# Local attention over 32 tokens: a new instruction order, one 128x128 product for v, and twelve small DMAs a unit

**Trace summary.** One profiled execution on the slowest core, in us unless ns is written; L12 is line 12 of the kernel. 1 busy time (PEld: TensorE's weight loads), 2 busy tenths in 40 slices (PEclk: granted clock), 3 DMA queues, 4 the chain that ended last, 5 costly groups with the idle time before them and its releaser, 6 DMA issues. The chain is left out here.

```text
span 5528.4 us, 198470 instructions
## 1 busy us (share of the span) xinstructions
PE 4928.1 (89%) x79698; PEld 3197.8 (58%) x79698; DVE 3654.9 (66%) x5907; ACT 3446.4 (62%) x7842; POOL 2985.0 (54%) x3701
## 2 busy tenths in 40 slices
PE   3888879998999889988999899988999868798898
PEld 1333356664666556664666566664666533575675
DVE  2777667764777467764777377755777344794893
ACT  3566757763777467764777377754777333673673
POOL 0000058872888268853888178854888000682880
PEclk7899999999999999999999899999999978999999
DMA  2100021110111011111111011110111000110111
GB/s 88 36 25 25 8 71 38 39 34 27 39 38 38 28 33 39 38 29 33 38 38 39 23 37 38 39 39 21 38 39 38 32 9 6 57 34 18 33 34 39
DMA packets 166644, 192.35 MB, mean 35 GB/s; under 512 B 49711, under 2 KB 119244, under 8 KB 164172
## 3 DMA queue, kind: packets, MB, share of 16 engines
q1 hardware_dynamic: 165708, 179.41, 12.1%
HBM read 44.87 MB, written 8.39 MB: 10 GB/s over the span
## 5 line engine op out<-in xcount | busy, mean ns | idle before, releaser
L790 POOL TENSOR_TENSOR arena<-arena 128x1024 f32<-128x1024 f32 x384 | 905.5, 2358 | 617.3 <-DVE arena L724 363.1
L708 ACT ACTIVATE arena<-psum 64x256 f32<-64x256 f32 x1536 | 580.3, 378 | 403.6 <-PE psum L626 390.3
L548 PE MATMUL psum<-arena 128*128 128x512 f32 x1536 | 747.9, 610 | 75.0 <-ACT arena L653 51.6
L796 POOL TENSOR_TENSOR arena<-arena,att_rinv 128x1024 f32<-128x1024 f32 x384 | 730.8, 1903 | 30.0
L439 POOL TENSOR_TENSOR arena<-arena,att_scale_qk 128x352 f32<-128x352 f32 x80 | 71.1, 928 | 1229.9 <-PEq L2125 595.6
L739 DVE TENSOR_REDUCE att_mx<-psum 128x8 f32<-128x512 f32 x384 | 265.4, 691 | 645.7 <-PE psum L589 645.7
L720 DVE TENSOR_TENSOR arena<-psum,arena 128x1024 f32<-128x1024 f32 x384 | 466.0, 1213 | 101.0 <-ACT arena L659 100.5
L626 PEld LDWEIGHTS psum<-arena 64*64 64x64 f32 x24576 | 399.5, 136 | 157.9 <-issue 157.7
L724 DVE TENSOR_TENSOR arena<-psum,arena 128x512 f32<-128x512 f32 x768 | 489.8, 678 | 0.0
L342 PE MATMUL psum<-hn,ffn_w 128*114 (+3 forms) x972 | 450.8, 615 | 32.0 <-ACT L360 32.0
L635 PE MATMUL psum<-arena 128*128 128x128 f32 x3072 | 459.9, 294 | 19.9 <-ACT arena L708 19.9
(11 more groups left out here) (207 smaller groups left out, 10443.2 us busy)
## 6 DMA issues: line engine op xcount, KB each, us to landing
arena<-arena SPq DMA_DIRECT2D x768, 64.0 KB
arena<-arena SPq DMA_DIRECT2D x1536, 32.0 KB
arena<-arena SPq DMA_DIRECT2D x128, 128.0 KB, 2.3
arena<-parts SPq DMA_DIRECT2D x384, 32.0 KB
arena<-in_L_wqkv SPq DMA_DIRECT2D x7, 1536.0 KB, 7.3
xres<-xa SPq DMA_DIRECT2D x32, 256.0 KB, 2.3
parts<-arena SPq DMA_DIRECT2D x16, 384.0 KB, 2.9
arena<-in_L_wo SPq DMA_DIRECT2D x7, 512.0 KB, 7.2
```

What stands on the lines that cost most here:

```text
L548: mm = nc.tensor.matmul(ps[:, side, :], s.h[:, tile % NT, :], att.wqkv[:, at:at + GW], start=True, stop=True, skip_group_check=True)
L708: ins = nc.scalar.activation(dst, src, ACT.Copy)
L790: nc.gpsimd.tensor_tensor(flat(s.qkr[:, n % 2, :, :]), flat(s.cos[:, :, :]), flat(s.sin[:, :, :]), ALU.add).then_inc(s.s_rotated, 1)
L796: nc.gpsimd.tensor_tensor(qk, qk, s.rinv[:, :].unsqueeze(2).to_broadcast([P, 2 * GH, HD]), ALU.mult).then_inc(s.s_normalised, 1)
```

**Old kernel.**

| | us |
|---|---|
| median of 3 runs (lowest, highest) | 5531.16 (5525.19, 5540.85) |
| the profiled execution, its span in the trace | 5530.2, 5528.4 |
| TensorE matmul busy (share of the span) | 4928.1 (89%) |
| VectorE busy | 3654.9 (66%) |
| ScalarE busy | 3446.4 (62%) |
| GpSimd busy | 2985.0 (54%) |
| TensorE busy in the stretch from 760 to 1160 us, inside the attention | 391.04 of 400.00, granted clock 1.00 |

**Reference program.**

```python
q, k, v = jnp.split(x @ Wqkv, 3, -1)          # then split into 16 heads of 64
q, k = l2norm(q) * qs, l2norm(k) * ksc        # then the rotary tables on both
bk2, bv2 = look(bk), look(bv)                 # 32 keys of the block before + 32 of the own block
sim = jnp.einsum('bhwie,bhwje->bhwij', bq, bk2) * 8.0
sim = jnp.where(mask, -jnp.finfo(sim.dtype).max, sim)
out = jnp.einsum('bhwij,bhwje->bhwie', jax.nn.softmax(sim, -1), bv2)
x = out_of_all_heads @ Wo + x
```

**Modification.** The change gives every engine a new order of its steps, and lets TensorE work on units up to four behind instead of three. The copies of q and k out of PSUM become two steps. v is one product of 128 rows and lands in token order (`vn`). The arrangement by halves of the head pairs, which the four products made before, is now made by DMA together with the moved copy: twelve DMAs a unit in place of six, which fill `vt` and `vs`, both in two buffers.

```diff
@@ -454,7 +454,8 @@
         sb, sem = m.sb, m.sem
         top = att.tables_end
         self.kt, top = m.carve(top, [P, 3 * 1024])
-        self.vt, top = m.carve(top, [P, self.U, 2, 4, HD])
+        self.vn, top = m.carve(top, [P, self.U, 2, 4, HD])
+        self.vt, top = m.carve(top, [P, 2, 2, 4, HD])
         self.vs, top = m.carve(top, [P, 2, 2, 4, HD])
         self.h, at = m.carve(0, [P, self.NT, P])
         self.sq, at = m.carve(at, [P, 2 * GW])
@@ -508,7 +509,7 @@
         U, G, NT, NB = self.U, self.G, self.NT, self.BLOCKS
         UNITS = SEQS * TILES * G
         H2 = HD // 2
-        SHIFTS = 16 * 6
+        SHIFTS = 16 * 12
         ps = m.psum
         p_qk, p_v, p_qt, p_kt, p_et = ps[:, 0:2, :], ps[:, 2, :], ps[:, 3, :], ps[:, 4, :], ps[:, 7, :]
         p_wo = ps[:, 3, 0:P]
@@ -553,7 +554,7 @@
 
             done(pe, s.s_q_copied, n - 1)
             done(pe, s.s_k_copied, n - 1)
-            done(pe, s.s_output_added, n - 3)
+            done(pe, s.s_output_added, n - 4)
             for side, bank in ((0, p_qt), (1, p_kt)):
                 for c in range(4):
                     mm = nc.tensor.transpose(bank[:, c * P:(c + 1) * P], s.qkr[:, n % 2, side, c * P:(c + 1) * P], m.ident[:, :])
@@ -602,16 +603,11 @@
             tile, g = split(n)
 
             done(pe, s.s_v_copied, n - 1)
-            for b in range(2):
-                for p in range(2):
-                    at = (2 * G + g) * GW + p * GW // 2
-                    mm = nc.tensor.matmul(ps[HD * p:HD * (p + 1), 2, b * GW // 2:(b + 1) * GW // 2], s.h[:, tile % NT, HD * b:HD * (b + 1)],
-                                          att.wqkv[:, at:at + GW // 2], start=True, stop=True, skip_group_check=True)
-            mm.then_inc(s.s_v_projected, 1)
+            at = (2 * G + g) * GW
+            nc.tensor.matmul(p_v, s.h[:, tile % NT, :], att.wqkv[:, at:at + GW], start=True, stop=True,
+                             skip_group_check=True).then_inc(s.s_v_projected, 1)
 
         def pe_values(pe, n):
-            done(pe, s.s_v_copied, n)
-
             shifted(pe, n)
             done(pe, s.s_weights_copied, n)
 
@@ -621,7 +617,7 @@
                 for b in range(NB):
                     for p in range(2):
                         rows, out = slice(HD * p, HD * (p + 1)), slice(HD * (b % 2), HD * (b % 2 + 1))
-                        v = s.vt[rows, n % U, b // 2, c, :] if b % 2 else s.vs[rows, n % 2, b // 2, c, :]
+                        v = (s.vt if b % 2 else s.vs)[rows, n % 2, b // 2, c, :]
                         at = GW // 2 + HD * c + 32 * (b // 2)
                         mm = nc.tensor.matmul(ps[out, 5 + p, at:at + 32], v, s.et[rows, c, 32 * b:32 * (b + 1)], start=True, stop=True, skip_group_check=True)
             mm.then_inc(s.s_values_weighted, 1)
@@ -629,7 +625,7 @@
         def pe_project_out(pe, n):
             done(pe, s.s_output_copied, n)
 
-            done(pe, s.s_q_copied, min(n + 2, UNITS - 1))
+            done(pe, s.s_q_copied, min(n + 3, UNITS - 1))
             done(pe, s.s_output_added, n - 1)
             for c in range(4):
                 mm = nc.tensor.matmul(p_wo, att.wo[:, 4 * split(n)[1] + c, :], s.ot[:, c, :], start=c == 0, stop=True, skip_group_check=True)
@@ -668,12 +664,17 @@
             done(act, s.s_inverse, n - 1)
             nc.scalar.activation(s.y0[:, :], s.lnv[:, :], ACT.Exp, scale=-0.5, bias=8 * float(np.log(2.0))).then_inc(s.s_guess, 1)
 
-        def act_qk(act, n):
+        def act_q(act, n):
+            done(act, s.s_transposed, n)
+
+            done(act, s.s_scores, n - 1)
+            nc.scalar.activation(flat(s.qt[:, :, :]), p_qt, ACT.Copy).then_inc(s.s_q_copied, 1)
+
+        def act_k(act, n):
             tile, g = split(n)
             done(act, s.s_transposed, n)
 
             done(act, s.s_scores, n - 1)
-            nc.scalar.activation(flat(s.qt[:, :, :]), p_qt, ACT.Copy).then_inc(s.s_q_copied, 1)
             src = p_kt.rearrange("p (c i s t) -> p c i s t", c=4, i=2, s=2)
             for slot in range(2):
                 at = k_place(tile, g, slot)
@@ -693,9 +694,8 @@
         def act_v(act, n):
             done(act, s.s_v_projected, n)
 
-            done(act, s.s_values_weighted, n - U)
             shifted(act, n - G)
-            nc.scalar.activation(s.vt[:, n % U, :, :, :].rearrange("p b c d -> p (b c d)"), p_v, ACT.Copy).then_inc(s.s_v_copied, 1)
+            nc.scalar.activation(s.vn[:, n % U, :, :, :].rearrange("p b c d -> p (b c d)"), p_v, ACT.Copy).then_inc(s.s_v_copied, 1)
 
         def act_out(act, n):
             done(act, s.s_values_weighted, n)
@@ -808,10 +808,13 @@
 
             done(sp, s.s_values_weighted, n - 2)
             for p in range(2):
-                first, second = slice(HD * p, HD * p + 32), slice(HD * p + 32, HD * (p + 1))
-                sp.dma_start(s.vs[first, k % 2, :, :, :], s.vt[first, k, :, :, :]).then_inc(s.s_v_shifted[k % 2], 16)
-                sp.dma_start(s.vs[second, k % 2, 1, :, :], s.vt[second, k, 0, :, :]).then_inc(s.s_v_shifted[k % 2], 16)
-                sp.dma_start(s.vs[second, k % 2, 0, :, :], s.vt[second, before, 1, :, :]).then_inc(s.s_v_shifted[k % 2], 16)
+                half, first, second = (slice(HD * p + lo, HD * p + hi) for lo, hi in ((0, HD), (0, 32), (32, HD)))
+                signal = s.s_v_shifted[n % 2]
+                for b in range(2):
+                    sp.dma_start(s.vt[half, n % 2, b, :, :], s.vn[HD * b:HD * (b + 1), k, p, :, :]).then_inc(signal, 16)
+                    sp.dma_start(s.vs[first, n % 2, b, :, :], s.vn[HD * b:HD * b + 32, k, p, :, :]).then_inc(signal, 16)
+                sp.dma_start(s.vs[second, n % 2, 1, :, :], s.vn[32:HD, k, p, :, :]).then_inc(signal, 16)
+                sp.dma_start(s.vs[second, n % 2, 0, :, :], s.vn[P - 32:P, before, p, :, :]).then_inc(signal, 16)
 
         def unit(step, eng, n):
 
@@ -830,48 +833,46 @@
 
             @block.tensor
             def _(pe):
-                for i in range(-1, UNITS + 3):
+                for i in range(-1, UNITS + 4):
+                    unit(pe_scores, pe, i - 2)
+                    unit(pe_transpose_weights, pe, i - 3)
                     unit(pe_qk, pe, i + 1)
-                    unit(pe_scores, pe, i - 1)
-                    unit(pe_project_out, pe, i - 3)
-                    unit(pe_transpose_weights, pe, i - 2)
+                    unit(pe_project_out, pe, i - 4)
+                    unit(pe_values, pe, i - 3)
                     unit(pe_v, pe, i)
-                    unit(pe_values, pe, i - 2)
                     unit(pe_transpose, pe, i)
 
             @block.scalar
             def _(act):
-                act_stage(act, 0)
-                act_stage(act, 2)
                 act.preload_act_table_set("natural_log_exp_and_others")
-                for i in range(-1, UNITS + 3):
-                    unit(act_weights, act, i - 3)
-                    unit(act_exp, act, i - 2)
-                    unit(act_out, act, i - 3)
-                    unit(act_qk, act, i - 1)
-                    unit(act_v, act, i - 1)
-                    if i > 0:
-                        unit(act_stage, act, i + 2)
-                    unit(act_guess, act, i)
-                    unit(act_squares, act, i + 1)
+                for i in range(-3, UNITS + 2):
+                    unit(act_v, act, i)
+                    unit(act_q, act, i)
+                    unit(act_stage, act, i + 3)
+                    unit(act_weights, act, i - 2)
+                    unit(act_k, act, i)
+                    unit(act_exp, act, i - 1)
+                    unit(act_squares, act, i + 2)
+                    unit(act_out, act, i - 2)
+                    unit(act_guess, act, i + 2)
 
             @block.vector
             def _(dve):
                 for i in range(-1, UNITS + 3):
+                    unit(dve_sums, dve, i + 1)
+                    unit(dve_rope, dve, i + 1)
                     unit(dve_maxima, dve, i - 1)
+                    unit(dve_weight_sums, dve, i - 1)
                     unit(dve_add, dve, i - 3)
-                    unit(dve_rope, dve, i + 1)
-                    unit(dve_sums, dve, i + 1)
-                    unit(dve_weight_sums, dve, i - 1)
 
             @block.gpsimd
             def _(pool):
                 for i in range(-1, UNITS + 2):
+                    unit(pool_rotate, pool, i)
+                    unit(pool_normalise, pool, i)
+                    unit(pool_clamp, pool, i + 1)
                     unit(pool_divide, pool, i - 2)
-                    unit(pool_newton, pool, i)
-                    unit(pool_normalise, pool, i)
-                    unit(pool_rotate, pool, i + 1)
-                    unit(pool_clamp, pool, i + 1)
+                    unit(pool_newton, pool, i + 1)
         m.phase_end()
 
 
```

(2 more changed lines are left out.)

**Outcome.** Run time went up by 7.5%.

The changed kernel takes 5944.32 us (median of 6 runs, 5936.47 to 5956.47) against 5529.78 us (median of 6 runs, 5514.25 to 5540.85) for the kernel before: a ratio of 1.0754, with a 95% interval of 1.0734 to 1.0775. It is 414.5 us slower. In the traces the spans are 5952.4 and 5528.4 us, 424 us apart.

The account below looks back on a forecast made before the run. SyncE's twelve DMA issues a unit were taken to bound the attention at 8.1 us, against TensorE's 7.49 before: 0.61 us more in 384 units, 234 us on 5531, gives 5765 us, range 5580 to 5880.

Parts of the forecast that it names:

- twelve issues a unit would exceed TensorE's time: Attention, SyncE: twelve DMA issues a unit need 7.3 to 9.0 us, about 8.2, above TensorE's 7.16 us.
- a deeper pipeline cannot hide it: Attention: a queue needing more time for a unit than every other engine sets the period, however many units are in flight.
- The size, 8.1 us a unit: Attention's period after the change, set by SyncE's issues: 8.1 us, 0.61 us more a unit, 234 us over 384 units.
- The six issues were put at 4.1 us: SyncE's six DMA issues a unit before the change: 3.67 us in one unit, 4.51 in another, mean 4.1 us.
- the prediction's own bound for twelve issues: Upper end of SyncE's time for twelve issues a unit, 7.3 to 9.0 us, if cost is per issue, not per byte.
- the wait for ScalarE's copy of k: TensorE in attention, before the second scores' mask: idle 0.19 us a unit, which the new order removes.
- v as one product would save 0.14 us a unit: TensorE in attention: four half-width products for v took 1.08 us, one full product 0.94 us, 0.14 us less.
- TensorE could then go at 7.16 us a unit: TensorE's attention unit if alone: 7.49 us less the 0.19 us wait and 0.14 us on v gives 7.16 us.
- TensorE would stand idle for the moved v ahead of the weighted sum: Attention after the change: TensorE idles there waiting for the shifted v, as SyncE's issues set 8.1 us a unit.
- The strongest way to the other side: Issues at 0.59 us or less leave TensorE the limit at 7.16 us: 127 us gone, 5404 us; chance of faster 0.17.

**Why the prediction was right in its cause and wrong in its size.**

The main cause of the 414.5 us is the number of DMAs that SyncE issues for each of the 384 units, twelve in place of six. An issue occupies SyncE for 0.64 us whatever it moves; twelve need 7.6 us, and with the delays by instruction transfers 8.6 us, while the changed kernel with its DMAs merged into six goes at 7.36 us a unit (326 issues in 400 us). With these six DMAs of twice the size, so the same 512 KB, the kernel took 5436.89 us (it leaves out the arrangement by halves of the head pairs); with twelve DMAs of a quarter of the bytes, the rest of v left out, 5929.31 us; with the twelve DMAs in the old order 5954.7 us (one execution each). The bytes do not matter, nor does the order.

- **That twelve issues a unit would exceed TensorE's time, and that a deeper pipeline cannot hide it: right.** SyncE waited 154.5 of 400 us before and 0.9 after. The Trainium skill ("DMA: Bandwidth & Descriptors", section "Issuing engines are not separate DMA queues") says that the time a sequencer takes to initiate a DMA is usually small relative to the DMA itself. Here the 0.64 us from issue to issue stand beside about 2 us from an issue to its landing, so about three DMAs are under way at once, and it is the issuing that limits the kernel: the measurement decides.
- **The size, 8.1 us a unit, so 0.61 us more and 234 us in all: wrong, and the step that failed.** The mean of units is 8.66 us after and 7.55 before, 1.11 us more. The six issues were put at 4.1 us from two units; over all 384 units before they take 4.38 us, and twice that, 8.76, would have been close. Then 8.1 was taken, below twice 4.1, and the upper end of the range, 5880 us, allows (5880 - 5531) / 384 = 0.91 us more a unit, so 8.4 us, although the prediction's own bound for twelve issues was 9.0. What two units could not give is how often an issue is long: 502 of 4608 after, which add 0.96 us a unit. The sum that holds is 12 x 0.636 = 7.63, plus 0.96, plus 0.07 of waiting: 8.66 us.
- **That the wait for ScalarE's copy of k would go with the new order: right; that it was 0.19 us in every unit: too much.** The 0.19 us came from one unit; in the whole trace before, TensorE waited 60.1 us for that copy, 0.16 us a unit, and with the new order alone not at all. The new order alone took 5459.06 us against 5528.43, 69 us or 0.18 us a unit. That this wait is all of the gain is not shown, as other waits of TensorE changed too. The gain is inside the change as well, and the issues hide it.
- **That v as one product would save 0.14 us a unit, and that TensorE could then go at 7.16 us a unit: too hopeful.** The kernels in the new order with six DMAs, with one product and with four, differ by 22 us, 0.06 us a unit, and they differ in their DMAs too. In the timelines the one product occupies TensorE for 1.12 us where the four took 1.08. With six issues a unit took 7.36 us.
- **That TensorE would stand idle for the moved v ahead of the weighted sum: wrong in this order.** In the whole trace after, it waited only 23.0 us there for a DMA. ScalarE waits instead, ahead of its copy of the next v, whose buffer may only be written once an earlier unit's DMAs have landed: 100.8 of 400 us. With the old order and the twelve DMAs it is TensorE that waits there, 43.0 of 400 us, and the kernel takes the same time.
- **The strongest way to the other side, issues closer than 0.59 us when twelve are queued: did not happen.** It was put at 5404 us. The step from one undisturbed issue to the next is 0.63 us before and 0.64 after.

So of what the change carried, the order and the one product are worth 5528.43 - 5436.89 = 92 us while the issues stay at six. The six more issues cost 5944.32 - 5436.89 = 507 us.

**What to carry to other kernels.**

Count the DMAs that one queue issues in a period and multiply by the pitch of its issues in the trace; an engine that only issues does not appear among the busy times, and its reserve is its wait between groups (154.5 of 400 us here before the change). Moving work from TensorE to many small DMAs pays only while that product stays below the period; fewer, larger DMAs, up to 128 KB here, cost the queue less even where they move more bytes. Take the pitch as a mean over a whole stretch, since the long issues are rare and two units show too few of them.

**What the runs showed of the hardware.**

The issue of a DMA by SyncE, with both ends in SBUF, took 0.59 us for 8, 16, 32, 64 and 128 KB alike, with 0.64 us from one to the next; the first after a pause took 0.50 to 0.54 us.

An issue becomes mostly 0.9 to 1.8 us long when it meets a transfer of instructions, on the queues q8 and q14: all 315 long issues before and all 502 after overlap one, while some 15% of the short ones do too. The trace of the change shows when such an issue is let go: at the end of 494 of the 518 transfers on q8 inside the attention an issue was under way, 493 of these are over 0.70 us long, and they end 0.37 us (median) after the transfer.

q8 follows TensorE's instructions. The change takes away 4608 of them (2304 matmuls and as many weight loads), and q8 carries 626 transfers in place of 644; with 64 matmuls and their weight loads a unit fewer ((77394 - 52818) / 384), so 49152 instructions, it carried 192 fewer. Both are 256 instructions a transfer. With those 192 gone the kernel, limited by SyncE, got 156 us faster: instructions of one engine delay the DMA issues of another. The Trainium skill ("Runtime: NRT & Kernel Launch", section "Instruction fetch mechanics") says that instructions are fetched in blocks of 16 KiB and that the cost of crossing a block is mostly hidden. The size agrees with the trace (10.26 MB in 626 transfers of q8, 16.4 KB each). That the cost is hidden does not hold for SyncE's issues here, to which the transfers add 0.96 us a unit. Which part of a DMA's issue waits for the transfer is not shown.
